# Four graph layers with normalised residuals: bias rows by broadcast, two hop products apart, and a new order on every queue

**Trace summary.** How to read it: one execution, slowest core, us unless ns; L and a number is a source line. 1 busy time by engine, 2 the same in 40 slices (tenths; PEclk the granted TensorE clock), 3 DMA queues, 4 the chain that set the end, 5 groups by cost and what they waited for, 6 DMA issues and landing times.

```text
span 236.0 us, 4891 instructions; the slowest of 8 cores (230.0 to 236.0 us)
## 1 busy us (share of the span) xinstructions
PE 222.8 (94%) x1500; PEld 204.5 (87%) x1500; DVE 159.2 (67%) x504; ACT 145.0 (61%) x319; POOL 132.3 (56%) x233
## 2 busy tenths in 40 slices
PE   6699999999999999999999999999999999999950
PEld 6677899989999999999999998998999989887830
DVE  0304237687857757985798786888597789883792
ACT  2235557757646788666484725835885287888723
POOL 1204054923996858994755816836356464747453
PEclk9955899999999999999999999999999999999995
DMA  6996020110010000000000000000000101011103
GB/s 98 307 303 199 9 65 27 47 44 3 1 44 3 0 4 0 1 3 0 0 3 1 0 4 0 3 1 0 1 3 0 47 1 44 0 56 37 47 0 133
DMA packets 8441, 9.11 MB, mean 39 GB/s; under 512 B 856, under 2 KB 7263, under 8 KB 8416
## 3 DMA queue, kind: packets, MB, share of 16 engines
q1 hardware_dynamic: 8404, 8.80, 12.7%
q10 hardware_dynamic: 12, 0.01, 0.0%
HBM read 6.70 MB, written 2.10 MB: 37 GB/s over the span
## 4 chain that ended last, share of the span: by engine, by line
PE 90%; DMA 2%; POOL 2%; DVE 1%; issue 1%; SPq 1%; ACT 1%; POOLq 0%
PE bank L557 20%; PE bank L559 19%; PE bank L558 19%; PE bank L572 9%; PE bank L565 3%; PE bank L707 3%; PE bank L722 3%; PE bank L793 3%; DMA adjT<-in_adjT 2%; PE bank L787 2%; PE bank L688 2%; PE bank L590 2%; PE bank L740 1%; POOL ln_rstd L1331 1%; PE bank L619 1%
## 5 line engine op out<-in xcount | busy, mean ns | idle before, releaser
L862 ACT ACTIVATE x<-x,ln_shift,ln_rstd 128x256 f32<-128x256 f32 x48 | 25.8, 593 | 3.4 <-POOL ln_shift L1334 3.4
L1331 POOL TENSOR_TENSOR ln_rstd<-ln_var_eps,neg_half 128x2 f32<-128x2 f32 x32 | 23.0, 719 | 2.7
L1326 POOL TENSOR_SCALAR ln_var_eps<-ln_mean_var 128x2 f32<-128x2 f32 x32 | 7.5, 234 | 22.1 <-DVE ln_mean_var L1041 20.6
L557 PE MATMUL bank<-w2c_hi,hT_hi 128*128 128x256 f32 x64 | 18.6, 290 | 0.0
L1118 DVE SCALAR_TENSOR_TENSOR h_act<-bank,deg_inv,hyp_b_row 128x512 f32<-128x512 f32 x16 | 11.9, 747 | 9.6 <-issue 7.4
L559 PE MATMUL bank<-w2c_hi,hT_lo 128*128 128x256 f32 x64 | 17.9, 280 | 0.0
L1035 DVE BATCH_NORM_STATS2 ln_stats<-x 128x6 f32<-128x256 f32 x48 | 17.8, 413 | 0.1
L558 PE MATMUL bank<-w2c_lo,hT_hi 128*128 128x256 f32 x64 | 17.9, 279 | 0.0
L1342 POOL TENSOR_TENSOR x<-x,b_b_rows 128x512 f32<-128x512 f32 x8 | 10.3, 1285 | 10.7 <-DVE x L1182 8.4
L822 ACT ACTIVATE qkv<-bank 128x384 f32<-128x384 f32 x16 | 7.5, 489 | 13.4 <-PE bank L559 12.7
L916 ACT ACTIVATE h_act<-h_act 128x512 f32<-128x512 f32 x16 | 10.0, 626 | 7.6 <-DVE h_act L1118 7.6
(11 more groups left out here) (182 smaller groups left out, 844.6 us busy)
## 6 DMA issues: line engine op xcount, KB each, us to landing
x_in<-in_x SPq DMA_DIRECT2D x8, 256.0 KB, 3.7
out<-y SPq DMA_DIRECT2D x8, 256.0 KB, 2.1
adjT<-in_adjT SPq DMA_DIRECT2D x8, 128.0 KB, 6.9
x<-in_w SPq DMA_DIRECT2D x3, 256.0 KB, 5.9
qkv<-in_w_hop SPq DMA_DIRECT2D x2, 384.0 KB, 9.1
h_act<-in_hyp_w1T SPq DMA_DIRECT2D x1, 512.0 KB, 9.4
y<-in_hyp_w2T SPq DMA_DIRECT2D x1, 512.0 KB, 10.6
w_qkv_raw<-in_w_qkv SPq DMA_DIRECT2D x1, 384.0 KB, 10.6
```

What stands on the lines that cost most here:

```text
L557: mm(dst, lhsT[0], rhs[0], start=start, stop=False)
L862: nc.scalar.activation(buf[p][:, g, :], buf[p][:, g, :], ACT.Identity, bias=shift[n][p][:, g:g + 1], scale=rstd[n][p][:, g:g + 1]).then_in ...
L1331: gp.tensor_tensor(rstd[n][p][:], var_eps[n][p][:], neg_half[:], ALU.pow).then_inc(rooted[n].sem, 1)
```

**Timings so far.**

| | before |
|---|---|
| time, median of 3 (lowest to highest) | 238.06 us (235.62 to 240.17) |
| the profiled execution's own time | 237.89 us |
| its span on the slowest core | 236.0 us |
| spans of the 8 cores | 230.0 to 236.0 us |
| mean granted clock, core 0 (slowest) / the others | 0.958 / 0.981 to 0.991 |
| busy: TensorE (PE), VectorE (DVE), ScalarE (ACT), GpSimd (POOL) | 94%, 67%, 61%, 56% |
| TensorE's instructions | 1500 products, 1500 weight loads |

**Reference program.**

```
L0  x = relu(A (x W1) + b1);  x = relu(A (x W2) + b2);  A (x W3) + b3
L1  H = (A != 0); conv(x) = D^-1 H B^-1 H^T (x W^T) + b
    h = layernorm(relu(conv1(x))) * gamma + beta;  conv2(h) + x
L2  q, k, v from x;  s = sum_m (q k^T * A) / sqrt(64);  softmax(s over the nodes) * v
L3  T = row-normalised A * exp(leaky_relu(s_j + s_i + ab))
    relu(x Wk0 + T x Wk1 + T T x Wk2 + bk0 + bk1 + bk2)
```

**Modification.**

- The four bias rows are read by DMA with a partition broadcast, each at its own place in the load queue; the three bk rows are added by POOL. The products with ones and their copies on ACT go.
- The exponentials of the score row are summed by ACT's accumulator on the transposed row in PSUM, in place of a product with ones.
- `y01` becomes `y1` and `y0`, one bank for the pair each; `y1` is copied by ACT, `y0` is read from PSUM by DVE, which adds bk (before: POOL, from the copy in SBUF).
- In the last pair the root, the norm and the store of the last layernorm go graph by graph; the norm is done by DVE as (x - mean) * rstd, without the shift column.
- `root` takes the power ahead of the negated mean; hop2 waits per graph.
- All plans are new: PE, ACT, DVE, POOL, and the load queue, which now has its constants in the plan. Six fills of 3 products each stand in TensorE's plan in place of 8 products ahead of the first h1.

```
 PE_PLAN = {
-    "ax": (5.14, 13.32, 19.16, 25.96, ...), "h1": (6.78, 16.89, ...),
-    "setup_bk": 11.58, "setup_b3_b2": 12.01, "setup_b1": 14.62,
-    "k": (12.88, 14.18, ...), "s2": (15.48, 21.75, ...),
+    "setup_fill5": 4.53, "ax": (5.76, 8.51, 11.95, 20.06, ...),
+    "setup_fill0": 7.21, "setup_fill4": 7.86, "h1": (9.46, 12.82, ...),
+    "setup_fill2": 10.87, "k": (11.52, 19.63, ...), "s2": (14.22, 22.33, ...),
     ...
-    "y01_0": (..., 212.09), "y01_1": (..., 214.36), "hop1": (..., 215.76), "hop2": (..., 218.28),
+    "y1": (..., 206.60), "hop1": (..., 208.97), "y0": (..., 209.84), "hop2": (..., 211.79),
+    "setup_fill3": 212.66, "setup_fill1": 213.31,
 DVE_PLAN = {
-    "incidence": (4.09, 7.82, ...), "ax_lo": (8.86, ...),
+    "incidence": (4.06, 9.33, ...), "ax_lo": (8.05, ...),
 POOL_PLAN = {
-    "alpha": (..., 213.53), "y0": (..., 216.64), "root3": (..., 217.99, 219.66, 221.59),
+    "alpha": (..., 208.04), "root3": (..., 206.04, 211.35, None),
+    "root_last_0": (..., 214.63), "root_last_1": (..., 215.73),
 # the load queue, in order
-    adj0 x0 w1 vec w2 adj1 x1 w3 adj2 x2 hyp_w1T hyp_w2T adj3 x3 w_qkv w_hop0 w_hop1 wvT ab adj4..7
+    adj0 x0 adj1 vec w1 x1 w2 adj2 x2 b3 hyp_w2T w3 b2 x3 adj3 wvT adj4 hyp_w1T adj5 adj6
+    x4 adj7 ab b1 x5 bk (spread of w2's sums) x6 w_hop0 w_hop1 w_qkv x7

-def spread(dst, n, start=True, stop=True):
-    return mm(dst, ones[0:1, :], rows[0:1, n], start=start, stop=stop)
+def load_row(dst, n):
+    sp.dma_start(dst, weights[n].partition_broadcast(P)).then_inc(const_in[n][0], 16)

-def prob_sum(p):
-    mm(bank[:, 0:G], ones[:], prob_e[p][:], start=True, stop=True).then_inc(prob_sum_ps.sem, 1)
 def exp(p):
+    for g in range(G):
+        row = bank_of("score", p)[:, g * N:(g + 1) * N]
+        nc.scalar.activation(row, row, ACT.Exp, bias=neg_max[p][:, g:g + 1],
+                             accum_out=prob_sum[p][:, g:g + 1]).then_inc(prob_summed.sem, 1)

-def y01_(g, p):
-    rows_by(bank[:], x3T[p], w_hop01, g).then_inc(y01_ps.sem, 1)
+def y_(k, ps, p):
+    for g in range(G):
+        for c in range(FC):
+            last = mm3(bank[:, g * F:(g + 1) * F], part(x3T[p], ALL, c, g, ALL),
+                       part(w_hop01, ALL, c, slice(k * F, (k + 1) * F)), ...)
+    last.then_inc(ps.sem, 1)

-def y0(p):                                   # POOL
-    gp.tensor_tensor(y[p][:], y01[p][:, :, 0:F], both(bk_sum[:]), ALU.add)
+def y0(p):                                   # DVE
+    v.tensor_tensor(y[p][:], bank_of("y0", p)[:]..., bk_sum[:]..., ALU.add)

 def hop2_(p):                                # PE
-    after(pe, hop1_sb, p)
     for g in range(G):
+        after(pe, hop1_sb, p, g + 1)
         mm(take("hop2", p, g)[:, 0:F], alphaT[p][:, g, :], hop1[p][:, g, :], ...)

+def root_last(g, p):                         # POOL, last pair
+    gp.tensor_scalar(var_eps["ln3"][p][:, one], mean_var["ln3"][p][:, one, 1], EPS, None, ALU.add)
+    gp.tensor_tensor(rstd["ln3"][p][:, one], var_eps["ln3"][p][:, one], neg_half[:, one], ALU.pow)
+def norm_last(g, p):                         # DVE, last pair
+    v.tensor_scalar(y[p][:, g, :], y[p][:, g, :], mean_var["ln3"][p][:, g, 0:1],
+                    rstd["ln3"][p][:, g:g + 1], ALU.subtract, ALU.mult)
+def store_half(g, p):
+    sp.wait_ge(last_normed, g + 1)
+    sp.dma_start(out_pairs[p][:, g, :], y[p][:, g, :])
```

More of the change, by code:

```diff
@@ L24 @@
 WARM_UP = 9
-FILLS = {("ax", 0): 0, ("h1", 0): 8, ("s2", 0): 0}
+FILL = 3
+FILLS = 6
 P = 128
@@ L45 @@
-    "gcn": (26.83, 36.29, 44.77, 61.04, 76.77, 87.10, 106.34, 124.20),
-    "setup_wa": 28.83,
[13 rows of a table removed]
-    "score": (108.34, 118.14, 140.50, 156.07, 168.58, 180.91, 183.62, 195.26),
-    "prob": (112.84, 124.90, 146.65, 162.12, 174.58, 186.11, 187.82, 199.43),
[4 rows of a table removed]
-    "s_row": (135.12, 157.77, 163.82, 181.13, 191.37, 202.90, 207.14, 211.87),
[3 rows of a table removed]
+    "setup_fill5": 4.53,
+    "ax": (5.76, 8.51, 11.95, 20.06, 27.14, 36.17, 53.84, 65.03),
+    "setup_fill0": 7.21,
+    "setup_fill4": 7.86,
+    "h1": (9.46, 12.82, 18.22, 25.74, 34.76, 49.03, 62.76, 74.38),
@@ new lines @@
+    "setup_fill2": 10.87,
+    "k": (11.52, 19.63, 23.74, 28.01, 60.05, 91.08, 101.36, 111.15),
+    "s2": (14.22, 22.33, 28.44, 37.03, 47.62, 57.51, 72.97, 86.54),
+    "setup_w2_sums": 15.63,
+    "as2": (17.36, 24.87, 32.12, 43.51, 51.57, 67.03, 83.14, 90.22),
+    "s3": (20.93, 29.85, 42.11, 52.44, 60.92, 79.46, 92.57, 120.64),
+    "gcn": (24.17, 34.06, 50.87, 59.35, 65.89, 85.84, 100.00, 132.91),
+    "kx": (31.25, 41.25, 64.16, 72.11, 87.95, 104.25, 111.58, 142.90),
+    "setup_wa": 32.98,
[12 rows of a table added]
@@ L70 @@
+    "score": (101.14, 114.73, 131.55, 148.92, 155.74, 172.19, 179.45, 187.85),
[3 rows of a table added]
+    "s_row": (128.09, 151.41, 165.32, 179.23, 187.63, 194.02, 202.47, 206.38),
[6 rows of a table added]
 }
 ACT_PLAN = {
[L72 to L79, removed]
@@ L89 @@
[L89 to L96, removed]
[4 rows of a table removed]
[L101 removed]
[4 rows of a table removed]
[L106 removed]
[3 rows of a table removed]
+    "adjT_hi": (4.06, 20.58, 30.55, 47.09, 52.76, 66.59, 66.94, 107.80),
@@ new lines @@
+    "ax_hi": (7.42, 11.07, 14.43, 23.03, 30.90, 42.81, 54.91, 66.10),
[11 rows of a table added]
+    "kx_hi": (34.34, 42.32, 65.23, 73.18, 89.02, 105.32, 114.06, 143.97),
[5 rows of a table added]
+    "setup_hops": 59.62,
+    "setup_w_qkv": 62.44,
[4 rows of a table added]
+    "setup_w_s": 102.91,
+    "exp": (103.05, 116.39, 132.87, 150.30, 157.13, 176.14, 183.17, 189.61),
[4 rows of a table added]
+    "edge": (127.83, 153.20, 165.66, 179.93, 186.81, 194.74, 202.31, 206.17),
+    "y1": (138.82, 155.94, 165.16, 181.71, 191.02, 196.78, 200.98, 208.93),
+    "norm3": (168.15, 178.17, 191.51, 197.28, 203.96, 207.86, 213.05, None),
@@ L147 @@
-    "prob": (113.78, 129.81, 147.54, 165.21, 178.41, 188.21, 190.96, 200.81),
[3 rows of a table removed]
-    "setup_w_s_lo": 123.39,
-    "x3T_lo": (128.28, 149.53, 158.24, 176.07, 187.61, 195.11, 200.92, 207.91),
-    "sums": (142.41, 162.22, 169.84, 186.05, 196.70, 208.50, 211.85, 216.56),
-    "sums_inv": (143.09, 163.00, 171.16, 186.62, 196.98, 208.79, 212.28, 217.07),
[9 rows of a table removed]
+    "incidence": (4.06, 9.33, 13.79, 20.72, 28.50, 33.81, 84.05, 98.76),
+    "ax_lo": (8.05, 11.71, 15.06, 24.22, 33.14, 43.63, 57.63, 67.45),
+    "setup_w1": 8.65,
@@ new lines @@
+    "edge_inv": (9.25, 14.06, 14.19, 24.14, 43.55, 49.75, 89.45, 107.22),
+    "setup_vectors": 9.61,
+    "setup_w2": 12.31,
+    "h1_lo": (13.19, 18.17, 26.66, 34.09, None, None, None, None),
+    "setup_w3": 17.57,
+    "h2_lo": (20.04, 27.84, 37.15, 49.83, None, None, None, None),
+    "deg_floor": (20.64, 23.77, 32.98, 40.70, 75.92, 99.03, 113.17, 141.96),
[4 rows of a table added]
+    "deg_rec": (32.69, 33.06, 47.08, 71.96, 78.87, 104.24, 113.37, 142.64),
+    "degree": (32.90, 33.73, 62.44, 75.07, 92.17, 104.56, 119.02, 143.58),
@@ new lines @@
+    "kx_lo": (36.56, 42.95, 66.09, 73.81, 90.81, 105.96, 116.08, 144.60),
+    "setup_w_s": 37.76,
[7 rows of a table added]
+    "moments_lnh": (54.41, 66.69, 83.29, 98.60, 114.48, 124.79, 138.75, 167.40),
[6 rows of a table added]
+    "scored": (100.21, 113.45, 130.10, 146.28, 152.41, 170.56, 175.40, 186.53),
+    "max": (102.00, 115.15, 132.41, 149.85, 156.47, 173.21, 182.26, 188.53),
+    "prob_inv": (104.32, 117.47, 135.86, 152.33, 164.62, 178.74, 184.77, 193.78),
+    "prob": (104.64, 118.15, 137.72, 158.16, 164.83, 180.26, 188.46, 195.44),
[3 rows of a table added]
@@ L164 @@
+    "setup_w_s_lo": 110.88,
+    "x3T_lo": (119.10, 130.93, 150.84, 173.71, 183.08, 190.19, 197.17, 202.64),
+    "sums": (137.35, 160.90, 174.88, 184.25, 191.60, 198.12, 206.15, 210.46),
+    "sums_inv": (137.64, 161.54, 176.43, 184.89, 192.19, 198.76, 206.79, 210.94),
[13 rows of a table added]
 }
 POOL_PLAN = {
-    "inc_w": (8.34, 9.68, 24.17, 32.20, 58.64, 79.97, 105.49, 112.00),
-    "weight": (9.16, 9.42, 23.91, 31.64, 57.04, 80.79, 88.38, 106.31),
-    "setup_hyp_w1T": 16.47,
-    "adjT_lo": (23.09, 26.33, 37.11, 52.38, 53.20, 75.62, 103.33, 117.40),
[5 rows of a table removed]
@@ L183 @@
-    "root3": (170.32, 184.69, 191.78, 198.49, 207.05, 217.99, 219.66, 221.59),
+    "weight": (4.06, 6.38, 15.94, 24.08, 32.60, 39.41, 98.02, 108.28),
+    "inc_w": (9.49, 14.31, 21.92, 24.39, 57.97, 61.28, 89.70, 107.47),
+    "adjT_lo": (15.12, 21.10, 38.59, 54.71, 60.46, 82.30, 85.89, 108.54),
[5 rows of a table added]
+    "setup_bk": 46.51,
+    "setup_w2c": 50.97,
+    "root_h": (55.53, 67.01, 84.79, 98.92, 116.35, 125.76, 139.12, 167.73),
+    "h2_lo": (None, None, None, None, 56.62, 70.42, 88.16, 115.01),
+    "setup_w_qkv": 63.77,
@@ L184 @@
+    "setup_hops": 74.52,
+    "root1": (79.28, 90.51, 102.16, 113.33, 130.95, 140.22, 157.12, 173.38),
+    "root2": (109.36, 121.34, 143.75, 165.08, 170.00, 182.92, 191.44, 197.33),
```

(217 more changed lines are left out.)

92 lines of the change are left out of this document (7 added, 85 removed), and 152 rows, old and new, of tables (ACT_PLAN, DVE_PLAN, PE_PLAN, POOL_PLAN).

**Estimate beforehand.** Bound by TensorE's own stream, its start and the end behind it; 4.9 + 1 - 1 + 2 + 1.5 = 8.4 us off 238.06 gives 229.7, up to 6 us more if half clock shortens; forecast 229, range 223 to 235.

**Effect.** Run time went down by 4.9%.

The changed kernel takes 225.53 us (median of 4, 225.46 to 225.73) against 237.91 us for the kernel before in the same runs: 12.4 us less, ratio 0.951 with a 95% interval of 0.945 to 0.958. The forecast was 229 us between 223 and 235. Measured once more beside the later experiments, it took 226.44 us against 239.32 us, ratio 0.956 (0.945 to 0.968). The ratios leave out executions in which a die ran slowed or that took over 1.5% longer than the quickest of their kernel (one of the changed kernel took 248.46 us, and four of seven of the kernel before fall out in the second comparison), while the medians keep them, so 0.956 is not the quotient of the two times before it.

What follows compares the result with a forecast made beforehand.

Steps and rivals of the forecast that it cites:

- Products with ones that spread the bias rows: TensorE's stream, in the half-clock stretch: removing the bias-row products saves 4.9 us on this core, about 2.5 us at full clock.
- The clock, "up to 6 us more": Half-clock stretch of TensorE: should it also become shorter, up to 6 us more gain, outside the 8.4 us sum.
- Softmax sum: TensorE's stream: the eight pairs' softmax-sum products leave it, at most 2.2 us busy, counted as 1 us gained.
- Split of y0 and y1: TensorE's stream: splitting y01 doubles its 512-column products, 0.23 against 0.12 us each, 96 x 0.01 = 1 us lost.
- Start: Before the first h1 product: axT_lo goes first and the next ax fills the 2.0 us wait, 1.5 us gained.
- the fills are neutral: TensorE's stream: fill products move to waits and should neither gain nor lose time.
- End: Behind TensorE's stream: y0 addition to DVE, fewer POOL operations in the last pair, stores per graph, 2 us gained.
- The way to the other side: w3 loads 3.4 us later, TensorE starves, 13 us more at half clock: 3 + 6.5 us lost, about 240; slower 0.06.

**Why the forecast held, and which of its terms did not.**

The forecast was 229 us (223 to 235) and faster; measured were 225.53 us, 12.4 us less than before. TensorE's stream on the slowest core is the main cause, in two parts. 5.8 us are the half clock on core 0: its span was 236.0 us before, where a core with the same program at full clock took 230.2, and after the change all eight took 222.6 to 223.7. The other 6.6 us came off the stream, its waits and the end on every core: products with a row of ones and softmax-sum products that are gone, an order in which TensorE waits less, and a shorter end. Term by term:

- **Products with ones that spread the bias rows, priced at 4.9 us on the slowest core.** They had taken 4.86 us there and 2.54 us on a core at full clock, and they are gone. But by themselves, with the clock kept, they were worth 1.5 us of span: with 18 fills ahead of the first h1 in place of 8 the kernel before ended at 230.0 to 230.6 us on seven of its cores, with the rows by DMA as well at 228.3 to 228.9. They had filled a wait for the low part of W2, which opened for 1.2 us. The new order closes it: no such wait is in the changed kernel's profile.
- **The clock, "up to 6 us more", left out of the sum.** This is the step that failed. The half clock cost core 0 6.8 us (5.8 of them in its span), of which 2.3 were in the price of the ones-products; 4.5 us were missing in the sum. It was treated as a chance, but the page before had the evidence: one core at a mean clock of 0.958 and 236.0 us, six at 0.987 to 0.991 and 230.0 to 230.9 us, and 2.0 us of idle TensorE just before the clock fell. Shown by experiment: ten more fills in that idle time, and nothing else, made the kernel before 6.3 us faster (234.02 against 240.36 us) with no core of the profile at half clock in its first 30 us; the bias rows by DMA in place of the ones-products, alone, made it 7.9 us faster (232.46 us) with the idle time still there and seven cores falling, for at most 6.9 us instead of 13.7. Both together gave 8.8 us. So idle time can start the stretch (not on every core), the ones-products go with a long one, and the change shortens the one and removes the other. Why products with one or three rows go with a long stretch is not shown; moving the rows also moved banks, copies and loads.
- **Softmax sum, 1 us.** The products took 1.1 us of the stream. Put back alone into the changed kernel they cost 1.8 us (228.25 against 226.44 us). The mechanism was right and the size low; 0.7 us of it is not explained.
- **Split of y0 and y1, 1 us lost.** Measured 0.2 us: all these products together took 23.6 us of the stream before and 23.9 after. A 256-column product starts 0.12 us after the one before and a 512-column one 0.23 us; the forecast took these two rounded figures apart and multiplied a hundredth by 96. By the Trainium skill, "TensorE: Matmul & The Clock Gate", section "Back-to-back issue gap", the isolated gap from start to start at full clock is the columns over 2.4 GHz and 2.5 ns: an estimate of 109 and 216 ns. The trace is a little above it in both, and near the same ratio. For a stream of products with weight loads the same section gives about 131 ns at 512 columns; with a weight load for each product this trace has 0.23 us, and the measurement decides.
- **Start, 1.5 us, from TensorE no longer waiting 2.0 us for the low half of the first ax.** On core 0 the first h1 came 0.2 us earlier, on core 4 0.6, and with the second pair's ax (0.9 us) already done; three fills behind it take 0.7 us back: 0.4 us gained on core 0, 0.8 on core 4. The wait went, but on core 0 one of 0.9 us for the second pair's x came. That the fills are neutral holds for those before the first h1 and not for these.
- **End, 2 us, from taking work off POOL, which was said to stand in the way.** From the last product to the end 7.1 became 6.6 us on core 0, and the wait before the last hop2 1.4 became 0.3: 1.5 us before rounding. The size was near, but the reason did not hold: the chain ran through POOL's three roots, but DVE had the last pair's mean and variance only at 231.01 us, 0.1 us before POOL's last root, and from the end of the last product to the end of the last norm core 0 takes 4.4 us in both kernels (the y0 addition that left POOL now stands on DVE there, 0.68 us). What fell is the wait before hop2 and the time from the last norm to the end of the span, 2.6 to 2.2 us, where the last store is now half as large.
- **The way to the other side: W3 loaded later, TensorE starved and again at half clock, about 240 us.** It did not come: the changed kernel's list of TensorE's waits has none for W3. The load that does matter is x of the second pair: in a second profile two cores waited 2.4 and 1.8 us for it, fell to half clock, and ended at 226.0 and 225.6 us, where five ended at 223.0 to 223.7. A third, at 225.3 us, kept its clock and waited 1.1 us for the layer-1 weights hyp_w2T, so the new load order is not free.

Without the clock term the sum was 8.4 us, and 12.4 were measured; the range held it because its lower end had room for the clock. That the other misses (the gains at the start 1.1 and at the end 0.5 us too high; the softmax sum's gain 0.8 us too low and the split's loss 0.8 us too high) cancel is luck.

**What to carry to other kernels.**

When eight cores run the same program and the time is the slowest one's, read the span and clock of every core first: the difference between the slowest core and the undisturbed ones is a term of its own, to be priced in the sum and not as a chance. Look at what TensorE did just before its clock fell, and at how few products follow in the same busy time; a short idle stretch in the start can be filled with products that compute nothing, and moving small products off TensorE pays one for one only where they didn't fill a wait. For back-to-back products take the distance of their starts in the chain, not the mean duration in the groups: 0.12 us here, against 0.28 us listed.
